# First layer: the normalisers' reciprocals as fp32 rows that transfers repeat on the channel partitions

## What was changed

Only a is split and spread now. The reciprocals stay fp32: four fp32 transposes bring a band's r to PSUM as eight rows (two halves by four steps) of 512 pixels, VectorE copies them to SBUF on partitions 0 to 7, and for each step SyncE's queue starts two transfers, each of which reads one row with a step of 0 and writes it to 64 channel partitions. The two buffers `r_sb` of before are kept. The order of the 32 columns is changed so that the rows come out by step and half.

```diff
@@ -170,10 +170,11 @@
         h_sb = carve(512)
         taps = carve(2 * VP * TAPS0).rearrange("p (n v w) -> p n v w", n=2, v=VP)
         junk = carve(2 * TAPS0).rearrange("p (n w) -> p n w", n=2)
-        a_st = carve(2 * 2 * 64)[0:AROWS, :].bitcast(BF16).rearrange("p (n k o) -> p n k o", n=2, k=2)
-        a_parts = carve(96).bitcast(BF16).rearrange("p (k g v) -> p k g v", k=2, g=GROUPS)
+        r_rows = carve(512)[0:2 * NQ]
+        a_st = carve(2 * 64)[0:AROWS, :].bitcast(BF16).rearrange("p (n o) -> p n o", n=2)
+        a_parts = carve(48).bitcast(BF16).rearrange("p (g v) -> p g v", g=GROUPS)
         ka, kb, a_pix, s_pix, r_pix = (carve(NV) for _ in range(5))
-        res_pix = [carve(NV) for _ in range(2)]
+        res_pix = carve(NV)
 
         at = 0
         resid = carve(RSLOTS * 1024).rearrange("p (n s f) -> p n s f", n=RSLOTS, s=2)
...
@@ -261,6 +263,10 @@
 
             return first_h_ps[n][p] if n < 2 else banks[0]
 
+        def column(q, t, s):
+
+            return 2 * (NQ * t + q) + s
+
         def on_pool(g):
 
             return g >= UB and g % UB in POOL_UNITS
...
@@ -319,6 +325,16 @@
 
                 half = 64 * (k % 2)
                 sp.dma_start(xt_sb[half:half + 64, tile_group(q)], xt[k, :, tile_group(q)]).then_inc(xt_in[q], 16)
+
+            def send_reciprocals(m):
+
+                n, q = divmod(m, NQ)
+                sp.wait_ge(rows_done, n + 1)
+                if m >= 2:
+                    sp.wait_ge(blur_done, m - 1)
+                for s in range(2):
+                    sp.dma_start(r_sb[C * s:C * s + C, m % 2],
+                                 r_rows[2 * q + s:2 * q + s + 1].unsqueeze(1).to_broadcast([1, C, 512])).then_inc(r_in[m % 2], 16)
 
             for q in range(NQ):
                 sp.dma_start(band_input(0)[:, 512 * q:512 * q + 512], x[0, :, 512 * q:512 * q + 512])\
@@ -333,13 +349,18 @@
             sp.dma_start(l1c[:, :], l1_const).then_inc(l1c_in, 16)
             sp.dma_start(bs_row[:, :], bs).then_inc(l1c_in, 16)
             sp.dma_start(sel_sf_all[:, :].bitcast(U16), sel_sf).then_inc(l1c_in, 16)
-            for n in range(NBAND - 1):
-                if n + 4 < NBAND:
+            load_x(4)
+            for m in range(2):
+                send_reciprocals(m)
+            for n in range(NBAND):
+                if n and n + 4 < NBAND:
                     load_x(n + 4)
                 for q in range(NQ):
-
-                    sp.wait_ge(bands_done, UB * n + 2 * q + 2)
-                    load_xt(n + 2, q)
+                    if n + 1 < NBAND:
+                        sp.wait_ge(bands_done, UB * n + 2 * q + 2)
+                        load_xt(n + 2, q)
+                    if NQ * n + q + 2 < NM:
+                        send_reciprocals(NQ * n + q + 2)
 
 
             sp.wait_ge(e_done, NM)
...
@@ -392,21 +413,29 @@
 
                 pe.wait_ge(relu_done, 2 * n + p + 1)
                 if n and p == 0:
-                    pe.wait_ge(stack_done[0], n)
-                sums = ksum_ps[:, 4 * NT * p:4 * NT * p + 4 * NT].rearrange("p (e t s) -> p t e s", e=2, t=NT)
+                    pe.wait_ge(stack_done, n)
                 for t in range(NT):
-                    mm = pe.matmul(sums[:, t], h_sb[:, 128 * t:128 * t + 128], w2_sb, start=True, stop=True)
+                    v = column(2 * p, t, 0)
+                    mm = pe.matmul(ksum_ps[:, v:v + 4], h_sb[:, 128 * t:128 * t + 128], w2_sb, start=True, stop=True)
                 mm.then_inc(ksum_ready, 1)
 
-            def turn_parts(n, k):
-
-                pe.wait_ge(parts_done[k], n + 1)
-                if n + k:
-                    pe.wait_ge(stack_done[1 - k], n + k)
-                if k and not is_last(n):
-                    pe.wait_ge(k1_done, n + 2)
-                pe.transpose(turned_a[k], a_parts[:, k].rearrange("p g v -> p (g v)"), ident16_sb)\
-                  .then_inc(parts_turned[k], 1)
+            def turn_parts(n):
+
+                pe.wait_ge(parts_done, n + 1)
+                if n:
+                    pe.wait_ge(stack_done, n)
+                    pe.wait_ge(k1_done, n + 1)
+                pe.transpose(turned_a, a_parts.rearrange("p g v -> p (g v)"), ident16_sb).then_inc(parts_turned, 1)
+
+            def turn_reciprocals(n):
+
+                pe.wait_ge(r_ready, n + 1)
+                if n:
+                    pe.wait_ge(rows_done, n)
+                for t in range(NT):
+                    mm = pe.transpose(r_turned[:, 128 * t:128 * t + 128], r_pix[:, 2 * NQ * t:2 * NQ * t + 2 * NQ],
+                                      ident32_sb)
+                mm.then_inc(r_turn_done, 1)
 
             def spread_a(n, u):
 
@@ -414,28 +443,13 @@
                 if g >= NABC:
                     pe.wait_ge(*abc_read(g - NABC))
                 if u == 0:
-                    pe.wait_ge(stack_done[0], n + 1)
+                    pe.wait_ge(stack_done, n + 1)
                 for t in range(NT):
-                    v = 2 * (NT * q + t) + s
+                    v = column(q, t, s)
                     mm = pe.matmul(abc_ps[g % NABC][:, 128 * t:128 * t + 128],
-                                   sel_a_sb[:, v:v + 1].to_broadcast([AROWS, 128]), a_st[:, n % 2, 0, :],
+                                   sel_a_sb[:, v:v + 1].to_broadcast([AROWS, 128]), a_st[:, n % 2],
                                    start=True, stop=True)
                 mm.then_inc(abc_ready, 1)
-
-            def spread_r(n, q):
-
-                m = NQ * n + q
-                if m:
-                    pe.wait_ge(rs_done, m)
-                if q == 0:
-                    pe.wait_ge(stack_done[1], n + 1)
-                for t in range(NT):
-                    for s in range(2):
-                        v = 2 * (NT * q + t) + s
-                        mm = pe.matmul(rs_ps[C * s:C * s + C, 128 * t:128 * t + 128],
-                                       sel_a_sb[:, v:v + 1].to_broadcast([AROWS, C]), a_st[:, n % 2, 1, :],
-                                       start=True, stop=True)
-                mm.then_inc(rs_ready, 1)
 
             def blur_pair(n, q, blocks):
 
@@ -466,11 +480,13 @@
                         if g < UNITS:
                             spread_a(*divmod(g, UB))
                     if q == 1 and not is_last(n):
-                        turn_parts(n + 1, 0)
+                        turn_parts(n + 1)
                     blur_pair(n, q, (5, NJ))
-                    if q == 0:
-                        turn_parts(n, 1)
-                    spread_r(n, q)
+                    if m == 0:
+                        pe.wait_ge(l1c_in, 48)
+                        turn_reciprocals(0)
+                    if q + 1 == NQ and not is_last(n):
+                        turn_reciprocals(n + 1)
                     if n + 2 < NBAND:
                         if 1 <= q <= 2:
                             hidden_sums(n + 2, q - 1)
...
@@ -666,12 +682,6 @@
                 t = taps[:, (NP * n + k) % 2].rearrange("p v w -> p (v w)")
                 act.activation(t, t, ACT.Exp).then_inc(tapexp_done, 1)
 
-            def keep_r(m):
-                act.wait_ge(rs_ready, m + 1)
-                if m >= 2:
-                    act.wait_ge(blur_done, m - 1)
-                act.activation(r_sb[:, m % 2], rs_ps[:, :], ACT.Copy).then_inc(rs_done, 1)
-
             def keep_a(g):
 
                 act.wait_ge(abc_ready, g + 1)
...
@@ -692,20 +702,14 @@
                         square(n + 2)
                     if g + 2 < UNITS:
                         weights(g + 2)
-                    if u % 2 == 0 and g:
-                        keep_r(g // 2 - 1)
                     if u in (2, 4) and n + 2 < NBAND:
                         relu(n + 2, u // 2 - 1)
                     if u == 6 and n + 2 < NBAND:
                         width(n + 2)
                     if u == 0 and not is_last(n):
-                        split_middle(n + 1, 0)
-                    if u == 6 and not is_last(n):
-                        split_high(n + 1, 1)
-                    if u == 7 and not is_last(n):
-                        split_middle(n + 1, 1)
+                        split_middle(n + 1)
                     if u == 7 and n + 2 < NBAND:
-                        split_high(n + 2, 0)
+                        split_high(n + 2)
                     if g + 4 < UNITS and on_pool(g + 4):
                         keep_a(g + 4)
...
@@ -878,12 +879,18 @@
                 dve.wait_ge(s_ready, NP * n + NP)
                 dve.wait_ge(s_act, VA * n + VA)
                 if n:
-                    dve.wait_ge(res_done[1], n)
+                    dve.wait_ge(r_turn_done, n)
                 dve.reciprocal(r_pix, s_pix).then_inc(r_ready, 1)
 
-            def keep_parts(n, k):
-                dve.wait_ge(parts_turned[k], n + 1)
-                dve.tensor_copy(a_st[:, n % 2, k, :], turned_a[k]).then_inc(stack_done[k], 1)
+            def keep_parts(n):
+                dve.wait_ge(parts_turned, n + 1)
```

(78 more changed lines are left out.)

## The computation

```python
def layer0(x, gauss_kernel, w1, b1, w2, b2):           # x: (8, 64, 256, 256)
    h = relu(einsum('bchw,co->bohw', x, w1) + b1)
    ks = relu(einsum('bohw,o->bhw', h, w2[:, 0]) + b2[0]) * 20.0 + 1.0
    sigma = ks / 3.0
    wgt = exp(-gauss_kernel / (2.0 * sigma[..., None, None] ** 2))   # 81 weights a pixel
    wgt = wgt / sum(wgt, axis=(-2, -1))                # the normaliser, one number a pixel
    low_freq = sum over u, v of xpad[:, :, u:u+H, v:v+W] * wgt[:, None, :, :, u, v]
    enhanced = x + low_freq
    return (enhanced - mean(enhanced)) / sqrt(var(enhanced) + 1e-05)
```

## Where the time went without the edit

| | before |
|---|---|
| median of 3 runs | 884.37 us |
| profiled execution, time | 884.88 us |
| profiled execution, span of its slowest core | 883.1 us |
| spans of the eight cores | 874.8 to 883.1 us |
| PE busy | 772.5 us (87%) |
| ACT busy | 455.4 us (52%) |
| DVE busy | 688.7 us (78%) |
| POOL busy | 696.4 us (79%) |
| mean rate of all transfers | 119 GB/s |

### Profiler output for the unedited kernel

The page is one execution under the profiler, slowest core; times in us unless marked ns, Lnnn a source line. Parts: engine busy times, 40 slices in busy tenths (PEclk is TensorE's granted clock), DMA queues, the critical chain, the costliest instruction groups (busy, mean ns, idle before and its releaser), DMA issues.

```text
span 883.1 us, 18173 instructions; the slowest of 8 cores (874.8 to 883.1 us)
## 1 busy us (share of the span) xinstructions
PE 772.5 (87%) x7106; PEld 364.0 (41%) x7106; DVE 688.7 (78%) x790; ACT 455.4 (52%) x985; POOL 696.4 (79%) x450
## 2 busy tenths in 40 slices
PE   5788888898988873779999999999998999999986
PEld 2576766676766762212232223222222322222222
DVE  0677777676777776788999989998997999989951
ACT  2999999999999983224232322233232233213110
POOL 2277888877888873498888899898978889898990
PEclk9799999999999996558999999999998999999988
DMA  9633443333332113342766767576766657676641
GB/s 223 187 101 108 118 139 111 111 99 98 111 112 61 53 39 80 75 93 51 150 137 144 144 129 156 122 157 130 150 138 127 134 121 154 133 149 137 139 101 48
DMA packets 46398, 105.31 MB, mean 119 GB/s; under 512 B 5885, under 2 KB 22654, under 8 KB 44394
## 3 DMA queue, kind: packets, MB, share of 16 engines
q1 hardware_dynamic: 36522, 69.87, 30.3%
q0 software_dynamic: 9504, 34.08, 21.4%
q10 hardware_dynamic: 288, 0.21, 0.1%
HBM read 36.24 MB, written 16.78 MB: 60 GB/s over the span
## 4 chain that ended last, share of the span: by engine, by line
PE 26%; POOL 24%; ACT 20%; DMA 12%; DVE 10%; issue 9%; SPq 0%; POOLq 0%; DVEq 0%; ACTq 0%
PE bank L540 13%; POOL work L1246 13%; DMA work<-work 10%; PE bank L524 6%; ACT work L686 6%; ACT work L660 5%; POOL work L1239 4%; POOL work L1189 4%; DVE work L1017 3%; ACT work L667 2%; PE bank L455 2%; ACT work L625 2%; DMA image<-in_x 2%; ACT work L673 2%; DVE work L903 1%
## 5 line engine op out<-in xcount | busy, mean ns | idle before, releaser
L1017 DVE TENSOR_TENSOR work<-bank,image 128x1024 f32<-128x1024 f32 (+1 forms) x264 | 311.5, 1202 | 49.0 <-PE bank L524 33.8
L540 PE MATMUL bank<-image,l1c 64*64 64x512 f32 x2304 | 295.2, 616 | 5.5 <-DVE work L1031 5.5
L1246 POOL TENSOR_TENSOR work<-work 128x1024 f32<-128x1024 f32 (+1 forms) x99 | 258.8, 2614 | 5.0
L524 PE MATMUL bank<-work,sel_sf 108*128 108x512 bf16 x585 | 176.7, 407 | 25.9 <-ACT work L763 16.0
L1239 POOL TENSOR_TENSOR work<-work 128x1024 f32<-128x1024 f32 (+1 forms) x66 | 157.5, 2386 | 43.9 <-DMA work<-work 39.5
L455 PE MATMUL bank<-work 128*64 128x128 f32 (+1 forms) x2304 | 151.8, 281 | 16.6 <-ACT work L686 16.6
L776 ACT ACTIVATE image<-work 128x1024 f32<-128x1024 f32 x31 | 32.8, 1059 | 246.7 <-POOL work L1246 246.7
L455 PEld LDWEIGHTS bank<-work 128*64 128x64 f32 x2304 | 129.2, 147 | 49.8 <-ACT work L686 31.7
L686 ACT ACTIVATE work<-work 128x1024 f32<-128x1024 f32 x128 | 134.6, 1051 | 12.3 <-POOL work L1189 6.4
L524 PEld LDWEIGHTS bank<-work,sel_sf 108*128 108x128 bf16 x585 | 41.8, 99 | 209.8 <-issue 66.2
L540 PEld LDWEIGHTS bank<-image,l1c 64*64 64x64 f32 x2304 | 71.3, 134 | 136.1 <-issue 120.3
(11 more groups left out here) (114 smaller groups left out, 785.7 us busy)
## 6 DMA issues: line engine op xcount, KB each, us to landing
work<-work POOLq DMA_DIRECT2D x64, 512.0 KB, 6.6
work<-image SPq DMA_DIRECT2D x128, 128.0 KB, 5.5
out<-work SPq DMA_DIRECT2D x64, 256.0 KB, 3.3
image<-in_x SPq DMA_DIRECT2D x14, 1024.0 KB, 6.0
work<-in_xt SPq DMA_DIRECT2D x51, 256.0 KB, 3.5
work<-in_xt SPq DMA_DIRECT2D x17, 288.0 KB, 3.9
image<-in_x SPq DMA_DIRECT2D x4, 256.0 KB, 6.2
work<-in_x SPq DMA_DIRECT2D x1, 1024.0 KB, 5.6
```

Source lines behind the costliest of these rows:

```text
L524: mm = pe.matmul(spread_ps[u % 2][:, 512 * k:512 * k + 512], sel_sf_sb[:, t, :], sf_st[:, i % 2, 512 * k:512 * k + 512], start=True, stop= ...
L540: mm = pe.matmul(conv_ps[C * h:C * h + C, s, :], wconv_sb[C * s:C * s + C, t, :], E[C * s:C * s + C, r0:r0 + 2, dx:dx + W], start=(t == 0) ...
L1017: dve.tensor_tensor(dst.rearrange("p (r w) -> p r w", w=W), spread.rearrange("p (r w) -> p r w", w=W), E[:, r0:r0 + rows_of(i), dx:dx + W] ...
L1246: pool.tensor_tensor(a, a, prod[POOL_TAPS[k]][:, 0:n], ALU.add).then_inc(pool_done, 1)
```

## Measured

The kernel now needs 39.9% more time.

The changed kernel takes 1239.07 us (median of four runs, 1237.51 to 1265.04) where the kernel before takes 886.59 us (median of four runs, 883.46 to 904.13): a ratio of 1.399, 95% interval 1.391 to 1.407. In some executions the cores of one die run some per cent longer at a lower granted clock, as cores 2 and 3 did in the profiled one here (1263.2 and 1257.1 us), so the ratios and the times of the experiments leave such executions out, and the rows of after come from core 6 of the other die, with a span of 1232.8 us.

A forecast was written before the change was run, and what follows sets the result against it. ScalarE bounds the kernel before; transfers reading one partition were to set the pace instead: 64 steps of 10.0 us, 640 us instead of 314, so 884 + 326 is about 1200 us, range 848 to 1290.

The forecast's parts named there:

- Which cost decides: New reciprocal transfers in layer 0: reads of one partition mostly queue, 10.0 us a step, twice the step's 4.9; slower: 0.65.
- How it was modelled: A step's 128 packets of 2 KB in q1, 0.117 us each, divided by 1.5, take 10.0 us.
- one and a half abreast: Assumed overlap of one partition's packet reads: 10.0 us a step; two or three abreast would give 7.5 or 5.0.
- The sum: The layer's 64 steps at 10.0 us: 640 us instead of 314; 884 + 326 is about 1200 us.
- What the relief of ScalarE is worth: ScalarE loses reciprocal evictions and bf16 split copies, 44 us in all; 8 to 12 lost to tighter coupling, 32 to 36 kept.
- the shortened ScalarE: ScalarE after losing 2.8 us a band; TensorE, losing spread matmuls and gaining four small fp32 transposes, stays just under it.
- The strongest other side: 16 engines read one partition abreast, transfers land in some 4 us, ScalarE keeps 32 to 36 us: 850 us; faster: 0.30.
- the slack of two buffers: The two steps that the reciprocal buffers leave, inside which transfers landing in some 4 us would be hidden.

## Review

### Why the prediction was right in its direction and time, and where it missed

**Which cost decides: right.** The prediction said that packets which all read one partition queue up, twice as long as a step may take, and forecast 1200 us with a range of 848 to 1290; the kernel takes 1239.07 us, where it took 886.59. The main cause of the outcome is the source of the new transfers. All 64 reads of a transfer leave through one narrow way out of SBUF, 256 KB a step in 10.4 us, about 25 GB/s, against 4.9 us that a step took before. With 64 source partitions in place of one, and the same bytes, packets, destinations and waits, the kernel took 874.58 us. The Trainium skill, "SBUF — State Buffer", section "Door 1: The DMA port swizzle", says that partitions 0 to 3 lie at one DMA port and measures 27.6 GB/s there. The runs agree, at 25 GB/s and in the grouping: four transfers a step that read partitions 0, 1, 2 and 3 gave 1254.82 us, four that read 0, 4, 8 and 12 gave 912.53 us.

**How it was modelled: right in size, wrong in kind.** The prediction counted packets, 0.117 us each and one and a half abreast, and came to 10.0 us a step; it measured 10.4. That the two lie so close is luck. The one and a half was a guess between rows. The queue's packets rose from 36522 to 46762, which is 80 a transfer and not the 64 that were counted, and by 160 a step the same working gives 12.5 us. And the pace isn't set by packets: with as many packets, but half the bytes in those with data, the step fell to 5.6 us and the kernel to 942.94 us. What limits is mainly bytes through the group of partitions that is read.

**The sum: right in its form, 28 us short.** 64 steps of 10.0 us gave 640 us for the layer, 326 more than before (884 + 326 is 1210, which it called about 1200). Layer 0 ended 354 us later, by the medians of the cores. The step took 10.4 us where it had taken 4.9, and 64 times the difference, 5.5 us, is 353. So the layer's growth is all in the pace of the steps, and the 0.4 us by which a step was forecast too short make 27 of the 28.

**What the relief of ScalarE is worth: wrong.** The prediction said that ScalarE would lose 44 us of work and that 32 to 36 of them would come off the time if the transfers were hidden: 850 us. With the transfers left out altogether the kernel took 875.42 us, 1% below the kernel before, so about 9 us came of the 44. This step failed: not 8 to 12 of the 44 us were lost, but about 35. That TensorE would stay just under the shortened ScalarE was true of the busy shares (85 against 92 of 100 us) and said little about the time. In the chain of work that ended last ScalarE's exponentials fell to 5.3%, and the chain ran along the loop of exponent, exponential, blur and the freeing of a weight buffer, and through TensorE's fixed order. That this loop took over is read from the chain; no run tested it. This miss didn't decide the outcome, because the cost on the other side was over 360 us.

**The strongest other side: wrong in its landing and in its time.** It supposed that the DMA engines read one partition as readily as many, so that the transfers would land in some 4 us inside the slack of two buffers. From one partition they landed in 13.1 us. Where the source was spread they landed in 3.7 us and were hidden; but the time was 875 us and not 850.

### What to carry to other kernels

Before one row is repeated on many partitions by a DMA, count its bytes by the source's group of partitions and not by the mean rate of the transfers: here 256 KB from one group took 10.4 us, although 16 DMA engines worked on it, and the loads that share its queue landed later too. If such a broadcast is wanted, spread its source over groups (four partitions four apart instead of four neighbours brought 1254.82 down to 912.53 us) or halve its bytes (942.94 instead of 1239.07 us). And before work is taken off the busiest engine, read how busy the next ones are and what loop joins them: with ScalarE at 98%, TensorE at 85% and GpSimd at 82%, 44 us of relief gave 9.

### What the runs showed of the hardware that wasn't expected

- The slow reads reached back to the issuer: starting one transfer took SyncE 4.8 us on the critical chain, where it took 0.5 to 0.6 us before. Loads from HBM that have nothing to do with the rows, but share the queue, landed in 13.3 instead of 3.5 us. Not all of this is the slow reads: with 64 source partitions they still took 8.0 us, and with the transfers left out 3.6.
- DMA engines that wait at a source count as busy: a share of 0.85 went with 77 GB/s, a share of 0.35 before with 111 GB/s. A busy share alone doesn't tell how much is moved.
- Reading partitions 0 to 3 in every step, in four transfers (1254.82 us), was hardly slower than rows 0 to 3 in two steps of a band and 4 to 7 in the other two, in two transfers a step (1239.07 us). The number of transfers differs too, so this comparison is rough; but it fits that two groups used one after the other bring little, while four used in turn within a step bring a lot (912.53 us).
- With TensorE idle for nearly half of layer 0, its granted clock was 0.66 of 2.4 GHz instead of 0.95, and the blur's matmuls of 128 columns took 369 ns on average instead of 293, and this doesn't show in the time: 64 steps at the pace of the transfers account for it.
